# AdaLN block on one core: dense stage and experts in one block, the shared feed-forward three half batches behind the router

## The chip, the cores and the metric

The kernel runs on one core of a Trainium2 chip, as one launch. The metric is device time in microseconds, from the execution's start to its end. The engines of the core are TensorE (PE; its weight loads are listed as PEld), VectorE (DVE), ScalarE (ACT), GpSimd (POOL) and SyncE (SP), which here only starts transfers. Each has its own list of instructions, and they meet through semaphores.

## What is computed

Four batches of 1024 tokens with 128 features pass an adaptive-layernorm block: attention with 16 heads (8 causal, 8 with a window of 32), then a feed-forward of two parts. One is shared by all tokens; the other sends each token to one of 16 experts, chosen by its largest logit. The reference, cut to the second half, which the change touches:

```python
h = _layernorm(x, axis=-1) * (1 + cb) + sb
x = x + gb * _L0_ffn_ref(h, ...)

def _L0_ffn_ref(hidden_states, w_router, gate_up_proj, down_proj, w_gate, w_up, w_down):
    logits = x @ w_router.T
    _, top_idx = jax.lax.top_k(logits, 1)
    scores = jax.nn.sigmoid(logits) * mask            # mask: one-hot of top_idx
    masked_inputs = scores.T[:, :, None] * x[None, :, :]
    gate, up = jnp.split(jnp.einsum('eth,ehf->etf', masked_inputs, gate_up_proj), 2, axis=-1)
    expert_out = jnp.einsum('etf,efh->eth', up * jax.nn.silu(gate), down_proj)
    shared = jax.nn.silu(x @ w_gate.T) * (x @ w_up.T) @ w_down.T
    return shared + expert_out.sum(axis=0)
```

All of it is float32 at this point; F, the inner width, is 256.

## The kernel before

`adaln_kernel` calls `setup`, `attention` and `feed_forward`. The last has three blocks, one behind the other, each with a list of instructions for each engine: `dense`, `experts` and `combine`. No engine starts a block before all have ended the one ahead.

**`dense`** works on eight half batches of 512 tokens (four tiles of 128), in `over_halves`; half n is batch n // 2, side n % 2. The order within a half is written out by hand in each engine's `step`, and is a software pipeline: in `step` n,
- the projection of the attention's output and the residual (`copy_attn`, `turn_attn`, `copy_attnT`, `project`, `residual`) are made for half n + 2. DVE takes the layernorm's statistics there, POOL computes 1/sqrt by `pow` (L1236), and DVE normalizes (`norm`, L1383);
- POOL scales the normalized rows (`scale`, L1241) and DVE adds the shift (`make_h2`, L1392); PE transposes them (`turn_norm`) and ACT writes the modulated transposed input `h2T` (`modulate`), for half n + 1;
- the router works on half n: PE logits (L1568), DVE the chosen expert (L1435 to L1441), ACT the sigmoid (`gates`, L1302), PE the rank of each token among those of its expert (`rank`), DVE the place of each row in the sorted buffer (`place_rows`). POOL then sends 512 rows to `sorted_d` in HBM with four indirect transfers (L1271) and waits until they have landed;
- the shared feed-forward works on half n too: PE gate (L1573), ACT Silu (L1330), PE up (L1582), DVE product (L1451), PE down (L1596), DVE adds it to `x_sb` (L1466).

POOL's order in a step is `norm` for half n + 2, `scale` for half n + 2, four transfers for half n, the wait for their landing. DVE's is: choice of the expert, `make_h2`, product, `residual` for half n + 2, `place_rows`, add, `norm` for half n + 2. In the last half `place_rows` comes ahead of the product. Behind the eight steps DVE makes the table of the experts' tiles (L1480 to L1499), PE turns it (L1604), DVE copies it into `table_rows` (L1502). SP and ACT write eight blank tails each behind the experts' rows (`blank_tails`, L1204). SP waits for the experts' weights and for the tails at the end of the block.

**`experts`** runs over 48 tiles of 128 sorted rows, each of one expert. For tile c, SP loads the rows (L1646; eight buffers, the load of tile c + 8 waits until the results of tile c are stored), PE transposes them (`turn`, L1735), ACT copies (L1678), DVE copies the expert's weights (L1710), PE multiplies gate and up (L1744), ACT and DVE make silu(gate) * up (L1685, L1717), PE down (L1753), ACT copies out (L1691), POOL scatters the rows to `expert_d` (L1663). `turn` runs three tiles ahead, gate and up one tile ahead.

**`combine`** loads the experts' rows, multiplies them by the gate row, adds and stores.

## Time and profile before

| | us |
|---|---|
| three runs | 609.27, 608.21, 606.21 |
| median | 608.21 |
| profiled execution | 605.8 |
| its span, first to last instruction | 604.1 |
| mean granted TensorE clock in the span | 0.913 |
| PE busy | 497.6 (82%) |
| DVE busy | 403.3 (67%) |
| ACT busy | 317.8 (53%) |
| POOL busy | 193.2 (32%) |

Times within the span are counted from its start. Attention ends near 384 us; the dense stage runs from there to about 489, the experts to about 585, and the combination to the end. The granted clock is a share of 2.4 GHz: 1.00 is that level, 0.50 is 1.2 GHz. Matmul ends are modelled, so the start of the next instruction says more than the length of the one before.

### The profile page before, as it was taken

The numbers are of one execution on the slowest core, as the hardware profiler recorded it, in microseconds if no ns is written. First come the engines' busy times: TensorE is split into PE (matmuls) and PEld (weight loads), VectorE is DVE, ScalarE is ACT, GpSimd is POOL, SyncE is SP. The second block draws the span as 40 slices with busy tenths as digits, with TensorE's granted clock in tenths as the row PEclk, the third lists the DMA queues.
The fourth block names the chain that finished last, engine by engine and source line by source line (L and its number), as shares of the span: only waits on it lengthen the run. The fifth ranks groups of instructions, "written<-read, shape, count | busy, mean of one in ns | idle before, by whom it ended". The sixth has DMA issues, their size and how long they took to land. (4 is left out here: it accounts for less than half of the span.)

```text
span 604.1 us, 15861 instructions
## 1 busy us (share of the span) xinstructions
PE 497.6 (82%) x6076; PEld 299.1 (50%) x6076; DVE 403.3 (67%) x979; ACT 317.8 (53%) x509; POOL 193.2 (32%) x278
## 2 busy tenths in 40 slices
PE   1886869999999999999999999698787439899820
PEld 1553424453544545445454543465555238889810
DVE  6694875958778695886959810379989615555507
ACT  0667005767587585766857588355553114455510
POOL 7542870010000101000010090135656405566624
PEclk9979556999999999999999999879999859999975
DMA  7159726033331313213133000480101312322227
GB/s 182 37 183 329 216 57 145 2 76 73 75 75 21 91 39 76 73 44 79 28 78 72 5 4 1 154 264 19 36 19 32 103 39 58 85 80 80 72 63 237
DMA packets 63530, 51.36 MB, mean 85 GB/s; under 512 B 24656, under 2 KB 48208, under 8 KB 63456
## 3 DMA queue, kind: packets, MB, share of 16 engines
q1 hardware_dynamic: 57168, 43.26, 26.7%
q0 software_dynamic: 2592, 5.33, 2.9%
q10 hardware_dynamic: 3696, 1.77, 1.0%
q8 instruction: 48, 0.79, 0.6%
q14 instruction: 26, 0.21, 0.1%
HBM read 31.82 MB, written 18.12 MB: 83 GB/s over the span
## 5 line engine op out<-in xcount | busy, mean ns | idle before, releaser
L867 ACT ACTIVATE work<-psum 128x1024 f32<-128x1024 f32 (+2 forms) x224 | 187.3, 873 | 121.1 <-PE psum L988 59.3
L901 DVE TENSOR_REDUCE work<-psum 128x1 f32<-128x512 f32 (+3 forms) x320 | 179.9, 630 | 20.8 <-PE psum L1074 19.6
L1066 PE MATMUL psum<-work 56*128 56x512 bf16 (+3 forms) x384 | 101.5, 353 | 6.3 <-DVE psum L886 6.0
L1024 PE MATMUL psum<-work 128*9 128x512 f32 (+3 forms) x768 | 80.6, 493 | 0.3 <-ACT work L881 0.3
L790 POOL TENSOR_TENSOR work<-work 128x32 bf16<-128x32 f32 x16 | 4.0, 253 | 238.0 <-DVE work L907 198.4
L978 PE MATMUL psum<-work 59*128 59x512 bf16 (+3 forms) x384 | 70.3, 331 | 2.5 <-ACT work L867 2.2
L1066 PEld LDWEIGHTS psum<-work 56*128 56x128 bf16 x384 | 30.5, 96 | 78.5 <-DVE work L901 64.3
L1663 POOL DMA_INDIRECT expert_d<-work x48 | 49.9, 1040 | 45.7 <-ACT work L1691 31.4
L1744 PE MATMUL psum<-work 128*128 128x128 f32 x384 | 53.0, 283 | 0.0
L938 DVE RECIPROCAL work<-psum 128x16 f32<-128x16 f32 x32 | 8.2, 255 | 62.0 <-PE psum L1049 62.0
L1744 PEld LDWEIGHTS psum<-work 128*128 128x128 f32 x384 | 48.9, 199 | 0.0
L1071 PE MATMUL psum<-mask_qk,halves 64*128 64x128 bf16 x256 | 44.5, 232 | 0.0
L1710 DVE COPY work<-work 128x768 f32 x48 | 26.9, 560 | 23.4 <-issue 23.1
L1074 PE MATMUL psum<-mask_qk,halves 64*128 64x64 bf16 x256 | 39.8, 198 | 0.0
L1717 DVE TENSOR_TENSOR work<-psum,work 128x256 f32<-128x256 f32 x48 | 20.4, 425 | 24.1 <-PE psum L1753 15.2
L1271 POOL DMA_INDIRECT sorted_d<-work x32 | 31.7, 989 | 14.3 <-issue 8.3
L1685 ACT ACTIVATE work<-psum 128x256 f32<-128x256 f32 x48 | 18.5, 385 | 29.9 <-PE psum L1744 29.9
L988 PE MATMUL psum<-mask_kq,halves 64*128 64x128 bf16 x256 | 33.0, 216 | 0.0
L978 PEld LDWEIGHTS psum<-work 59*128 59x128 bf16 x384 | 24.6, 94 | 16.3 <-ACT work L867 10.8
L1038 PE MATMUL psum<-work 128*9 128x160 f32 (+2 forms) x576 | 30.1, 283 | 1.9 <-ACT work L881 1.3
L1003 PE MATMUL psum<-mask_lk,halves 64*128 64x320 bf16 x256 | 31.5, 300 | 0.2 <-ACT work L867 0.2
L984 PE MATMUL psum<-mask_kq,halves 64*128 64x64 bf16 x256 | 30.7, 192 | 0.0
(197 smaller groups left out, 923.8 us busy)
## 6 DMA issues: line engine op xcount, KB each, us to landing
work<-q_parts_d SPq DMA_DIRECT2D x64, 64.0 KB
work<-gate_up_dram SPq DMA_DIRECT2D x1, 4096.0 KB, 14.3
work<-sorted_d SPq DMA_DIRECT2D x48, 64.5 KB, 1.9
q_parts_d<-work SPq DMA_DIRECT2D x12, 256.0 KB, 3.8
k_parts_d<-work SPq DMA_DIRECT2D x12, 256.0 KB, 3.8
work<-q_parts_d SPq DMA_DIRECT2D x32, 96.0 KB
work<-k_parts_d SPq DMA_DIRECT2D x32, 96.0 KB
v_d<-work SPq DMA_DIRECT2D x4, 576.0 KB, 4.6
```

The costliest lines, as they stand in the source:

```text
L867: act.activation(dst, src, ACT.Exp).then_inc(s_exp, 1)
L901: dve.tensor_reduce(maxes[G][:, SIDE[h], first:first + by * (count - 1) + 1:by], bank[:, 0:count * cols].rearrange("p (c k) -> p c k", c=c ...
L978: mm = pe.matmul(bank, k_rep[u][products(f, KM), p, kb * P:(kb + 1) * P], q_rep[u][products(f, KM), p, q0:q0 + w], start=j == 0, stop=not ...
L988: mm = pe.matmul(bank[:, 0:P], masks["halves"][side(f), 1, :], masks["kq"][side(f)].rearrange("p a c -> p (a c)"), start=False, stop=True, ...
L1003: pe.matmul(psum[:, 2 * (n % 2) + f, 0:2 * BAND].rearrange("p (c q) -> p c q", c=2), masks["halves"][side(f), a, :], masks["lk"][side(f), ...
L1024: mm = pe.matmul(psum[32 * h:32 * h + VW, OUT, q0 - half * HALF:HALF], v_u[u][:, kb, h, :], probs[(s * STEPS + c) % NPROBS][:, SIDE[h], 0: ...
L1066: mm = pe.matmul(bank[:, to:to + cols], q_rep[u][products(f), p, qt * P:(qt + 1) * P], k_rep[u][products(f), p, k0:k0 + cols], start=to == ...
L1071: pe.matmul(diagonal, masks["halves"][side(f), 0, :], masks["qk"][side(f)].rearrange("p a c -> p (a c)"), start=False, stop=False, skip_gr ...
L1074: mm = pe.matmul(diagonal[:, ROWS:P], masks["halves"][side(f), 1, :], masks["qk"][side(f), 0, :], start=False, stop=True, skip_group_check ...
L1271: pool.indirect_dma_start(sorted_d[:, :], bass.IndirectOffsetOnAxis(ap=pos[c][:, t:t + 1], axis=0), rows[c][:, t, :], None).then_inc(s_sca ...
L1663: pool.indirect_dma_start(expert_d[:, :], bass.IndirectOffsetOnAxis(ap=h_in[c % 8][:, E:E + 1].bitcast(I32), axis=0), y_out[c % 4], None). ...
L1744: mm = pe.matmul(psum[:, 2 + c % 2, f * P:(f + 1) * P], w_tile[c % 4][:, f * P:(f + 1) * P], h_inT[c % 4], start=True, stop=True)
```

## The change

`dense` and `experts` no longer open blocks of their own. Each returns one function for each engine, and `feed_forward` opens a single block in which every engine runs its list of `dense` and goes on with its list of `experts`. What the end of the block guaranteed is now waited for by name: SP waits for the table, for all scatters and for all tails before it loads rows, DVE for the table and the weights, PE for the table, the placing and the last residual. The experts use PSUM banks 1 to 6 in place of 0 to 5, and their buffers lie behind those of the dense stage.

The shared feed-forward of half m is done in step m + 3 (`LATER = 3`). Steps 0 to 2 have none; steps 3 to 7 do halves 0 to 4; halves 5 to 7 follow the loop, the table being made between the add of half 4 and the product of half 5. `h2T` has five buffers. ACT issues its tails in groups of three, three and two ahead of the Silus of halves 5, 6 and 7.

```diff
+LATER = 3
-    stage, attnT, xn, h2T = part(HALF), part(HALF), part(HALF), part(HALF)
+    stage, attnT, xn = part(HALF), part(HALF), part(HALF)
+    h2T = [part(HALF) for _ in range(LATER + 2)]
...
+    def on_sync(sp):
-            blank_tails(sp, 0)
-            sp.wait_ge(s_ew, 48)
-            sp.wait_ge(s_tail, 16 * NE)
+        blank_tails(sp, range(0, NE, 2))
...
         def modulate(b, c, more):
...
-                if not isinstance(n, int) or n > 0:
-                    act.wait_ge(s_up, n)
-                act.activation(h2T, psum[:, 2, :], ACT.Identity, scale=mod_b[:, 1:2], bias=mod_b[:, 0:1])\
+            if n >= LATER + 2:
+                act.wait_ge(s_up, n - LATER - 1)
+            act.activation(h2T[n % (LATER + 2)], psum[:, 2, :], ACT.Identity, scale=mod_b[:, 1:2], bias=mod_b[:, 0:1])\
...
+    def on_scalar(act):
...
-                act.wait_ge(s_gate, n + 1)
-                act.wait_ge(s_act, n + 1)
-                act.activation(silu, psum[:, 4:6, :], ACT.Silu).then_inc(s_silu, 1)
+            if n >= LATER:
+                silu_of(n - LATER)
...
-            blank_tails(act, 1)
+        odd = range(1, NE, 2)
+        for m in range(HALVES - LATER, HALVES):
+            at = m - HALVES + LATER
+            blank_tails(act, odd[3 * at:3 * at + 3])
+            silu_of(m)
...
+    def on_vector(dve):
...
-                dve.wait_ge(s_up, n + 1)
-                dve.wait_ge(s_silu, n + 2)
-                dve.tensor_tensor(act_s, psum[:, 6:8, :], silu, ALU.mult).then_inc(s_act, 1)
+            if n >= LATER:
+                multiply(n - LATER)
...
-                x4 = tiles_of(x_sb, b, c)
-                dve.wait_ge(s_dn, n + 1)
-                dve.tensor_tensor(x4, psum[:, 0, :].rearrange("p (t e) -> p t e", t=4), x4, ALU.add).then_inc(s_x3, 1)
+            if n >= LATER:
+                add_shared(n - LATER)
...
+        for m in range(HALVES - LATER, HALVES):
+            multiply(m)
+            if m == HALVES - LATER:
+                dve.wait_ge(s_turned, 1)
+                dve.tensor_copy(table_rows, psum[0:1, 3, 0:2 * P]).then_inc(s_table, 1)
+            add_shared(m)
...
+    def on_tensor(pe):
...
-                    pe.wait_ge(s_x3, b * 2 + c + 1)
+                if n - 2 > LATER:
+                    pe.wait_ge(s_x3, n - 2 - LATER)
+                pe.wait_ge(s_attnT, n)
...
+            if n >= LATER:
+                gate_of_shared(n - LATER)
...
+            if n >= LATER:
+                up_of_shared(n - LATER)
...
+            if n >= LATER:
+                down_of_shared(n - LATER)
...
+        for m in range(HALVES - LATER, HALVES):
+            gate_of_shared(m)
+            up_of_shared(m)
+            if m == HALVES - LATER:
+                pe.wait_ge(s_columns, 1)
+                for n, column in enumerate((expert_f, row_f)):
+                    mm = pe.matmul(psum[0:1, 3, n * P:(n + 1) * P], column, ident[:, :], start=True, stop=True)
+                mm.then_inc(s_turned, 1)
+            down_of_shared(m)
...
+def experts(nc, sem, psum, ident, sorted_d, expert_d, w_all, expert, tile_row, part, ready):
...
+        sp.wait_ge(ready["table"], 1)
+        for s in ready["rows"]:
+            sp.wait_ge(s, 64 * B)
+        sp.wait_ge(ready["tails"], 16 * NE)
...
+        dve.wait_ge(ready["table"], 1)
+        dve.wait_ge(ready["weights"], 48)
...
+        pe.wait_ge(ready["added"], 2 * B)
+        pe.wait_ge(ready["placed"], 1)
+        pe.wait_ge(ready["table"], 1)
```

The helpers `silu_of`, `multiply`, `add_shared`, `gate_of_shared`, `up_of_shared` and `down_of_shared` hold the instructions of the lines taken out, for half m.

TensorE, first half of the dense stage, before, from the logits of half 0: gate and up matmuls of 512 columns stand ahead of the projection (the one on `wo_gated`) of half 2.

```order
L1568 MATMUL psum<-wr,work 128x16 x4
L1573 MATMUL psum<-work,wg 128x512 x2
L1515 MATMUL psum<-ident,work 128x128 x4
L1582 MATMUL psum<-work,wu 128x512 x2
L1537 MATMUL psum<-ident,work 128x128 x4
L1525 MATMUL psum<-wo_gated,work 128x128 x4
```

The same place in the changed kernel, from the logits of half 0 to those of half 1:

```order
L1635 MATMUL psum<-wr,work 128x16 x4
L1560 MATMUL psum<-ident,work 128x128 x4
L1582 MATMUL psum<-ident,work 128x128 x4
L1570 MATMUL psum<-wo_gated,work 128x128 x4
L1600 MATMUL psum<-work 128x64
L1601 MATMUL psum<-work 128x64
L1603 MATMUL psum<-work 128x48
L1603 MATMUL psum<-work 128x32
L1603 MATMUL psum<-work 128x16
L1635 MATMUL psum<-wr,work 128x16 x4
```

The matmuls on `wg`, `wu` and, further down, `wd_gated` are gone from this half.

TensorE, end of the dense stage, before: up and down of half 7, the table's columns (1x128), then the ends of two blocks and the first expert tiles.

```order
L1582 MATMUL psum<-work,wu 128x512 x2
L1596 MATMUL psum<-wd_gated,work 128x128 x8
L1604 MATMUL psum<-ident,work 1x128 x2
L1206 UNCONDITIONAL_BRANCH
L1728 UNCONDITIONAL_BRANCH
L1735 MATMUL psum<-ident,work 128x128 x3
L1744 MATMUL psum<-work 128x128 x4
```

The same place in the changed kernel, from up and down of half 4 on:

```order
L1616 MATMUL psum<-work,wu 128x512 x2
L1626 MATMUL psum<-wd_gated,work 128x128 x8
L1610 MATMUL psum<-work,wg 128x512 x2
L1616 MATMUL psum<-work,wu 128x512 x2
L1661 MATMUL psum<-ident,work 1x128 x2
L1626 MATMUL psum<-wd_gated,work 128x128 x8
L1610 MATMUL psum<-work,wg 128x512 x2
L1616 MATMUL psum<-work,wu 128x512 x2
L1626 MATMUL psum<-wd_gated,work 128x128 x8
L1610 MATMUL psum<-work,wg 128x512 x2
L1616 MATMUL psum<-work,wu 128x512 x2
L1626 MATMUL psum<-wd_gated,work 128x128 x8
```

Three feed-forwards now stand between the last step and the transposes of the first expert rows, which follow with no branch between.

## Rows read from the trace of the kernel before

**Rows 1.** Busy time in stretches of 10 us, all engines, granted clock, DMA
```profile
core 0: us, PE busy (x) PEld busy (x) DVE busy (x) ACT busy (x) POOL busy (x), PEclk, DMA share, GB/s
394.00:404.00 10.00, 9.22 (x32) 5.85 (x32) 7.15 (x25) 6.19 (x9) 3.54 (x7) 0.67 1.06 328
...
424.00:434.00 10.00, 8.34 (x48) 5.87 (x48) 9.04 (x35) 4.39 (x5) 5.66 (x7) 1.00 0.06 21
...
474.00:484.00 10.00, 2.72 (x20) 1.86 (x18) 4.69 (x14) 0.00 (x0) 4.96 (x6) 0.75 0.51 139
...
490.00:500.00 10.00, 7.30 (x34) 6.71 (x35) 3.44 (x7) 2.26 (x8) 0.26 (x1) 0.52 0.21 53
```

**Rows 2.** In order of time, DVE, half 0: start, length, line, idle time ahead
```profile
402.64 1.22 DVE L1451 TENSOR_TENSOR work<-psum,work 128x1024 f32<-128x1024 f32 x1 [1.70 <-PE psum L1582]
403.78 0.22 DVE L1354 COPY work<-mod_rows 128x128 f32<-128x128 f32 x1
403.97 0.69 DVE L1361 TENSOR_TENSOR x_sb<-psum,x_sb 128x512 f32<-128x512 f32 x1
...
408.22 0.69 DVE L1466 TENSOR_TENSOR x_sb<-psum,x_sb 128x512 f32<-128x512 f32 x1
```

**Rows 3.** In order of time, POOL and DVE, one round of step 1
```profile
418.38 1.05 POOL L1236 TENSOR_TENSOR work<-work 128x4 f32<-128x4 f32 x1 [2.08 <-DMA sorted_d<-work]
...
419.46 1.12 DVE L1383 TENSOR_SCALAR work<-x_sb,work 128x128 f32<-128x128 f32 x4 [0.80 <-POOL work L1236]
...
428.80 1.04 POOL L1236 TENSOR_TENSOR work<-work 128x4 f32<-128x4 f32 x1 [1.96 <-DMA sorted_d<-work]
```

**Rows 4.** In order of time, half 7, the table and the tails
```profile
468.44 1.96 PE L1573 MATMUL psum<-work,wg 128*128 128x512 f32 x4
...
470.38 1.96 PE L1582 MATMUL psum<-work,wu 128*128 128x512 f32 x4
...
472.38 1.23 DVE L1451 TENSOR_TENSOR work<-psum,work 128x1024 f32<-128x1024 f32 x1 [0.19 <-PE psum L1582]
473.11 7.86 ACTq L1204 DMA_DIRECT2D sorted_d<-blank  x8
...
473.65 1.86 PEld L1596 LDWEIGHTS psum<-wd_gated,work 128*128 128x128 f32 x16 [2.15 <-DVE work L1451]
473.65 2.05 PE L1596 MATMUL psum<-wd_gated,work 128*128 128x128 f32 x16 [1.32 <-DVE work L1451]
...
475.75 0.69 DVE L1466 TENSOR_TENSOR x_sb<-psum,x_sb 128x512 f32<-128x512 f32 x1 [2.14 <-PE psum L1596]
...
480.25 0.15 DVE L1499 TENSOR_SCALAR work<-work 128x1 f32<-128x1 f32 x1
```

**Rows 5.** In order of time, PE, gate matmuls of half 2 and what follows
```profile
417.63 1.96 PE L1573 MATMUL psum<-work,wg 128*128 128x512 f32 x4
419.43 0.60 PE L1515 MATMUL psum<-ident,work 128*128 128x128 f32 x4
```

**Rows 6.** In order of time, experts: tile 0, tile 6, stores of tiles 15, 20, 25
```profile
489.79 0.56 DVE L1710 COPY work<-work 128x768 f32 x1 [7.87 <-issue]
...
493.92 1.91 PE L1744 MATMUL psum<-work 128*128 128x128 f32 x8
...
499.74 0.96 POOL L1663 DMA_INDIRECT expert_d<-work  x1 [15.85 <-ACT work L1691]
...
506.53 1.06 PE L1744 MATMUL psum<-work 128*128 128x128 f32 x8
...
510.59 1.05 POOL L1663 DMA_INDIRECT expert_d<-work  x1 [0.40 <-issue]
...
526.39 1.15 POOL L1663 DMA_INDIRECT expert_d<-work  x1 [1.49 <-ACT work L1691]
...
534.36 1.06 POOL L1663 DMA_INDIRECT expert_d<-work  x1 [1.12 <-ACT work L1691]
...
542.20 1.04 POOL L1663 DMA_INDIRECT expert_d<-work  x1 [0.99 <-ACT work L1691]
```

More of the change, by code:

```diff
@@ L1115, in feed_forward, with _ @@
     expert, tile_row = table_rows[:, 0:ET], table_rows[:, P:P + ET]
-    behind = at[0]
-    dense(nc, sem, psum, x_sb, attn_sb, ident, mod_cols, mod_rows, dense_w, gate_up, down, sorted_d, w_all,
-          table_rows, part)
-    at[0] = behind
-    experts(nc, sem, psum, ident, sorted_d, expert_d, w_all, expert, tile_row, part)
+    *of_dense, ready = dense(nc, sem, psum, x_sb, attn_sb, ident, mod_cols, mod_rows, dense_w, gate_up, down, sorted_d,
+                             w_all, table_rows, part)
+    of_experts = experts(nc, sem, psum, ident, sorted_d, expert_d, w_all, expert, tile_row, part, ready)
+    with nc.Block() as block:
+        @block.sync
+        def _(sp):
+            of_dense[0](sp)
+            of_experts[0](sp)
+        @block.gpsimd
+        def _(pool):
+            of_dense[1](pool)
+            of_experts[1](pool)
+        @block.scalar
+        def _(act):
+            of_dense[2](act)
+            of_experts[2](act)
+        @block.vector
+        def _(dve):
+            of_dense[3](dve)
+            of_experts[3](dve)
+        @block.tensor
+        def _(pe):
+            of_dense[4](pe)
+            of_experts[4](pe)
     combine(nc, sem, x_sb, attn_sb, mod_rows, expert_d, out)
+LATER = 3
 def dense(nc, sem, psum, x_sb, attn_sb, ident, mod_cols, mod_rows, dense_w, gate_up, down, sorted_d, w_all,
@@ L1608, in experts @@
-def experts(nc, sem, psum, ident, sorted_d, expert_d, w_all, expert, tile_row, part):
+    def on_sync(sp):
+        w_e = w_all.rearrange("p (e w) -> p e w", e=NE)
+        sp.dma_start(w_e[:, :, 0:2 * F], gate_up.rearrange("e h f -> h e f")).then_inc(s_ew, 16)
+        for f in range(2):
+            sp.dma_start(w_e[:, :, 2 * F + f * E:2 * F + (f + 1) * E],
+                         down[:, f * P:(f + 1) * P, :].rearrange("e p h -> p e h")).then_inc(s_ew, 16)
+        blank_tails(sp, range(0, NE, 2))
@@ L1768, in combine @@
+    return on_sync, on_gpsimd, on_scalar, on_vector, on_tensor
 def combine(nc, sem, x_sb, attn_sb, mod_rows, expert_d, out):
```

795 lines of the change are left out of this document (392 added, 403 removed).

## The prediction

> **What bounds the kernel now.** The profiled execution took 605.8 us, 604.1 of it the span; the median of the three runs is 608.21. I work on the profiled execution and carry the difference over. I read the table of stretches first, then the order of time on each engine from the start of the dense stage (about 384 us) to the experts (489 to 580), and looked at each wait for what ended it.
>
> In the steady part of the dense stage TensorE and VectorE both look full: in 424 to 434 us PE is busy 8.34 of 10.00 us and DVE 9.04 [rows 1]. Neither sets the pace. Follow POOL's order through step 1: `pow` starts at 418.38 after 2.08 us of waiting for POOL's last scatter to land, DVE normalizes at 419.46 after waiting 0.80 us for it, and the next `pow` starts at 428.80, again behind a landing [rows 3]. So the ring is `pow`, DVE normalization, POOL's scale, four scatters, their landing, and again: 428.80 - 418.38 = 10.42 us, with DVE waiting inside it. PE and DVE work fills gaps of that ring.
>
> At the end of the stage it is otherwise. The last shared feed-forward runs from 468.44 (gate) to 475.75 (add), then DVE makes the table of expert tiles until 480.40 [rows 4]. PE does only four short matmuls after 475.7; the stretch 474 to 484 has PE busy 2.72 of 10.00 us at a granted clock of 0.75, and 490 to 500 is at 0.52 [rows 1]. The last scatters, the blank tails and the end of the block carry that pause to the first gate and up matmul of the experts, at 493.92 [rows 6]. This pause of some 18 us is what the change can fill.
>
> In the experts the pace is mostly that of the eight row buffers. The stores of tiles 0, 5, 10 and so on wait longest for ScalarE: tile 0's starts at 499.74, tile 15's at 526.39, tile 20's at 534.36, tile 25's at 542.20 [rows 6]. Five tiles take 7.84 us (the last two of these) to 8.88 (the mean of the first three rounds). So the stage's end hangs on when the first store starts.
>
> **The change, part by part.**
>
> First, the opening half. Before, DVE waits 1.70 us for the up matmuls, multiplies at 402.64, copies a scale row at 403.78 and takes the next residual at 403.97, and adds the shared rows at 408.22, ahead of the next normalization [rows 2]. The multiplication and the add leave this half: 403.78 - 402.64 = 1.14 us for the one and 0.69 for the other, 1.83 us. The wait of 1.70 us goes too if the output projection, now right behind the transposes on PE, is ready by then: in the new order nothing of 512 columns stands ahead of it. Together 3.53 us; I take 3.4, since operations that follow one another on DVE overlap by about 0.1. The bounds are 1.8 (the projection is late by all of the wait) and 3.5. The new idle time is hidden by nothing, so POOL's first scatters come earlier by the same 3.4.
>
> Second, the other two light halves. Each loses 1.83 us of DVE work, about 5.5 us of PE work, and a table load and a Silu on ACT. All of it lay beside POOL's ring of 10.42 us, where DVE already waited 0.80 us [rows 3]. Worth: nothing. The bounds are 0 and 0.8 for both together, should a ring have waited for DVE somewhere.
>
> Third, halves 3 to 7. Each does the same kinds of work as before, on inputs three halves older. The normalized input has five buffers in place of one, so ScalarE no longer waits for the up matmuls before it writes one. Zero, as long as PE keeps up. The multiplication of half 4 thus falls at 472.38 - 3.4 = 468.98 [rows 4].
>
> Fourth, the tail, which is the price. What stood three times inside the ring now stands behind it, gate, up, down in strict order, with a multiplication by DVE ahead of each down. The terms: the down matmuls start 1.27 us after the multiplication does (473.65 - 472.38), and occupy PE for 1.86 us (their weight loads) [rows 4]; gate to the next PE work is 1.80 us (417.63 to 419.43) [rows 5]; up takes 1.96 us until DVE sees it [rows 4].
> - Down of half 4 starts at 468.98 + 1.27 = 470.25. PE then has gate and up of half 5 done at 470.25 + 1.86 + 1.80 + 1.96 = 475.87.
> - DVE's table, ahead of the multiplication of half 5, ends as far behind the multiplication of half 4 as before: 480.40 - 472.38 = 8.02, so 477.00. DVE is the later one, by 1.1 us. Down of half 5: 477.00 + 1.27 = 478.27.
> - A further half costs 1.86 + 1.80 + 1.96 + 1.27 = 6.89 us. Down of half 6: 485.16; down of half 7: 492.05.
> - The last add starts 2.10 us later (475.75 - 473.65) and takes 0.69, so 494.84. DVE's first copy of expert weights (0.56 us) [rows 6] ends at 495.40, and the first gate and up of the experts starts at about 495.5, where it was 493.92.
>
> What else could be last there is not. The last scatters come 3.4 us earlier with POOL's ring. Eight tails take ScalarE 7.86 us [rows 4], about 1 us each; its last two are behind the Silu of half 6, which ends near 483, so they are issued by 485.3. That leaves 8 us and more for their landing and the first row loads. SyncE no longer crosses a block's end: the three microseconds of it are gained on a path that is not the last one, so I count nothing.
>
> Fifth, the experts start at full clock. Before, from the first gate and up to the first store were 499.74 - 493.92 = 5.82 us, at a clock of 0.52 in that stretch. At full clock tile 6 needs 510.59 - 506.53 = 4.06 us [rows 6], and tile 0 has one set of down matmuls less ahead of it (0.4). I take 3.7, between 3.6 and 4.1. First store: 495.5 + 3.7 = 499.2, against 499.74. From there the stage and the combination are as before.
>
> **Sum.** 499.2 - 499.74 = -0.5 us: the light halves give 3.4, the tail takes back the pause, and the clock gives what is left. 605.8 - 0.5 = 605.3, and on the median 608.21 - 0.5 = **607.7 us**. The bounds: +1.6 if the opening wait stays, -0.8 from the light halves, +0.4 and -0.1 from the first store, and for the tail up to 0.5 us in either direction, the spread of its handovers. Own range 606.3 to 610.2 (-1.4, +2.5).
>
> **The rivals.**
> Rival A, faster: the experts' buffers turn over faster from the start. Tile 0's store to tile 15's took 26.65 us in three rounds; at 7.84 us a round (534.36 to 542.20) it would be 23.52 [rows 6]. For it: in the new kernel all eight rows can be loaded, the weights in place and PE at full clock before the stage starts, while before the first tiles ran at 0.52. Against: the low clock touched the first round alone (tile 0's gate and up matmuls take 1.91 us, tile 6's 1.06), and the three together still took 26.65. Worth 3.13 us: 607.7 - 3.1 = **604.6**.
>
> Rival B, slower: the three light halves leave PE little to do, its clock falls to 1.2 GHz, and it is still there when the moved work arrives in half 3. The place is the gate and up matmuls of half 3. In 394 to 404 us the granted clock was 0.67 with PE busy 9.22 us, so a slow start is real [rows 1]. At the lower level a full half holds 2 x 8.34 = 16.7 us of PE work, 6.3 more than the ring. If that lasts for one half, POOL's ring waits for it: 607.7 + 6.3 = **614.0**. It decides from the point where up of half 3 is later than the multiplication wants it. Against: in half 3 PE starts its list well ahead of DVE, since it had nothing heavy before, and the first half of before came back to full clock within such a half.
>
> Rival C, slower: PE stops for 1.27 us in each half of the tail, waiting for the multiplication, and the clock falls there. In the steady part PE also stops for DVE and ScalarE in every half, and 424 to 434 shows 1.00 [rows 1]. The three last halves at 1.2 GHz would cost 3 x (1.86 + 1.80 + 1.80) = 16.4 us: 624.1.
> The Trainium skill, "TensorE: Matmul & The Clock Gate", section "A second HAM failure mode: psum-queue depth-cycling", says that short idle spells of PE between groups of matmuls can make its clock swing between its two levels, and that throughput is lost between the bursts. By it rival C would be the outcome, 624.1 where my sum is 607.7; the steady halves of this trace, with such spells and a clock of 1.00, speak against it.
>
> **How the numbers follow.** The forecast has 0.60, rival A 0.21, rival B 0.16, rival C 0.03. Likeliest: 607.7. The forecast and A hold 0.81, so the range runs from A's 604.6 less 0.8 (the light halves' bound) to the forecast's upper bound 610.2 with 0.8 more for the spread of the runs, whose highest and lowest lie 3 us apart: 603.8 to 611.0. A measurement of this kernel tells about 0.5% from no change, 3 us: 605.2 to 611.3 counts as the same. A is faster by that (0.21, and 0.01 of the forecast), B and C are slower (0.19, less 0.01 for a B cut short): 0.22, 0.60, 0.18.
>
> **What would show it.** Right: DVE's first residual behind the opening near 401.1 in place of 403.97; POOL's `pow` every 10.4 us in the light halves, DVE waiting 2 to 3 us for it; the multiplication of half 4 near 469.0; the last three multiplications near 477.0, 483.9 and 490.8; the first gate and up of the experts at 495.5 with a granted clock of 1.00 around it; the first store at 499.2. Wrong: light halves shorter than 10 us (POOL's ring was not the bound); a clock below 1.00 after the first heavy half or between 470 and 495 (B or C); a last-ending wait of SyncE for the tails or rows with PE idle before the first expert tile; rounds of five tiles near 7.8 from the start (A).

## The result, and the profile after

| | before | after |
|---|---|---|
| median (us) | 608.42 | 612.90 |
| lowest, highest | 606.21, 610.38 | 609.66, 617.97 |
| profiled execution, its span | 605.8, 604.1 | 615.6, 613.8 |
| mean granted TensorE clock | 0.913 | 0.902 |

Both medians are of seven runs; in every ratio below, executions more than 1.5% above the fastest of their kernel are left out as slow ones, of which there were none here. The ratio is 1.0096, 95% interval 1.0056 to 1.0137: the change makes the kernel slower, by about 5.8 us (the medians themselves differ by 4.5). Forecast were 607.7 and a range of 603.8 to 611.0; the measured time lies outside of it.

Five marks cut the span of each profiled execution into six pieces that leave no time out; the last column sums to the difference of the spans, 9.70 us.

| piece, us | before | after | more |
|---|---|---|---|
| start to the dense stage's first instruction (attention) | 384.34 | 388.30 | +3.96 |
| to POOL's last scatter into `sorted_d` | 98.59 | 94.90 | -3.69 |
| to the first store of the experts (the pause) | 16.81 | 22.26 | +5.45 |
| first to last store of the experts | 78.84 | 80.02 | +1.18 |
| last store to the combination's first load | 6.74 | 9.38 | +2.64 |
| combination to the end | 18.78 | 18.94 | +0.16 |

The first row is code that the change leaves alone. Over the 14 profiled executions of this study it lay between 383.9 and 388.3, whatever the kernel, so its 3.96 us are scatter of single executions. The other five rows make +5.74, close to what the ratio says. The experts' own 78.84 and 80.02 lie within what all kernels here show, 76.35 to 80.13, so I count them as scatter too. What is left to explain is -3.69, +5.45 and +2.64.

**The light halves did what was forecast.** DVE in half 0 after, in order of time, at the place of [rows 2], and POOL's `pow` from there on:

```profile
404.39 0.21 DVE L1386 COPY work<-mod_rows 128x128 f32<-128x128 f32 x1
404.53 0.68 DVE L1393 TENSOR_TENSOR x_sb<-psum,x_sb 128x512 f32<-128x512 f32 x1
```

```profile
406.96 1.39 POOL L1262 TENSOR_TENSOR work<-work 128x4 f32<-128x4 f32 x1 [3.10 <-DVE work L1405]
418.19 1.04 POOL L1262 TENSOR_TENSOR work<-work 128x4 f32<-128x4 f32 x1 [1.59 <-DMA sorted_d<-work]
428.70 1.04 POOL L1262 TENSOR_TENSOR work<-work 128x4 f32<-128x4 f32 x1 [1.56 <-DMA sorted_d<-work]
438.75 1.04 POOL L1262 TENSOR_TENSOR work<-work 128x4 f32<-128x4 f32 x1 [1.54 <-DMA sorted_d<-work]
```

Neither a product nor a wait for one stands ahead of the copy of the scale row; the residual starts 16.23 us behind the stage's start, where it was 19.63 [rows 2]. The first `pow` here starts 18.66 us behind that start, before 22.07. The next two are 11.23 and 10.51 us apart, before 11.97 and 10.42 [rows 3]; each waits for a landing, as before. Against the first `pow` of the stage (390.49 before, 394.03 after) the `pow` of half 2 comes at 15.92 and 12.93 us.

**TensorE's clock fell, and stayed down through the light halves.** The stretches after, all engines; the columns are those of [rows 1]:

```profile
402.00:412.00 10.00, 6.26 (x39) 6.02 (x38) 9.45 (x37) 3.26 (x6) 4.96 (x9) 0.67 0.68 187
412.00:422.00 10.00, 5.27 (x28) 4.60 (x28) 7.18 (x30) 2.45 (x5) 5.97 (x7) 0.50 0.08 26
422.00:432.00 10.00, 10.00 (x41) 6.51 (x40) 7.24 (x32) 5.23 (x7) 6.17 (x6) 0.66 0.09 29
432.00:442.00 10.00, 6.71 (x39) 5.55 (x39) 8.92 (x35) 2.58 (x3) 5.66 (x7) 0.83 0.08 26
464.00:474.00 10.00, 7.86 (x41) 6.05 (x42) 7.51 (x27) 3.18 (x4) 6.36 (x6) 0.83 0.10 34
474.00:484.00 10.00, 6.72 (x30) 3.48 (x28) 7.22 (x19) 1.02 (x1) 5.83 (x6) 1.00 0.40 121
484.00:494.00 10.00, 8.62 (x43) 5.69 (x44) 2.94 (x5) 1.02 (x1) 0.16 (x1) 1.00 0.15 40
494.00:504.00 10.00, 7.36 (x45) 5.27 (x44) 4.13 (x7) 2.57 (x7) 0.00 (x0) 1.00 0.18 46
```

From 412 to 422 us, in the light halves, PE was busy 5.27 us and ran at 1.2 GHz (0.50), and the first heavy half began at that level: its gate matmuls took 3.76 us, where up, after the clock had risen, took 1.88.

```profile
425.06 3.76 PE L1610 MATMUL psum<-work,wg 128*128 128x512 f32 x4
...
429.18 1.88 PE L1616 MATMUL psum<-work,wu 128*128 128x512 f32 x4
```

POOL's ring did not wait for it: its `pow` came 10.51 and 10.05 us after the one before. A second dip, in the last step of the loop (466 to 470 us at 0.60 and 0.54), did leave a mark. The down matmuls at 466.42 took 3.67 us where the next ones take 2.05, and DVE waited 1.97 us for them:

```profile
466.42 3.67 PE L1626 MATMUL psum<-wd_gated,work 128*128 128x128 f32 x16 [1.33 <-DVE work L1430]
...
470.19 0.69 DVE L1435 TENSOR_TENSOR x_sb<-psum,x_sb 128x512 f32<-128x512 f32 x1 [1.97 <-PE psum L1626]
...
474.67 1.22 DVE L1430 TENSOR_TENSOR work<-psum,work 128x1024 f32<-128x1024 f32 x1 [0.18 <-PE psum L1616]
475.95 2.05 PE L1626 MATMUL psum<-wd_gated,work 128*128 128x128 f32 x16 [1.32 <-DVE work L1430]
```

So the product of half 4 starts 86.37 us behind the stage's start. Before, the product of the last step was 88.04 behind it: PE's chain gained 1.67 us of the 3.4, while POOL's scatters gained 3.69. One step earlier the product was still 3.28 us ahead of before (76.84 against 80.12); the rest went in the last step, which took 9.53 us from product to product where before took 7.92.

**The tail is as long as its sum said.** Products of halves 5 to 7, the last scatter, the last tails, the row loads, the last add and the first expert tile, in order of time:

```profile
482.79 1.23 DVE L1430 TENSOR_TENSOR work<-psum,work 128x1024 f32<-128x1024 f32 x1
...
483.20 0.96 POOL L1297 DMA_INDIRECT sorted_d<-work  x1 [0.30 <-issue]
...
488.55 1.38 ACTq L1235 DMA_DIRECT2D sorted_d<-blank  x2
489.59 1.23 DVE L1430 TENSOR_TENSOR work<-psum,work 128x1024 f32<-128x1024 f32 x1 [2.74 <-PE psum L1616]
...
492.06 8.10 SPq L1704 DMA_DIRECT2D work<-sorted_d  x8
...
496.39 1.23 DVE L1430 TENSOR_TENSOR work<-psum,work 128x1024 f32<-128x1024 f32 x1 [2.74 <-PE psum L1616]
...
499.76 0.69 DVE L1435 TENSOR_TENSOR x_sb<-psum,x_sb 128x512 f32<-128x512 f32 x1 [2.14 <-PE psum L1626]
...
500.86 0.56 DVE L1769 COPY work<-work 128x768 f32 x1 [0.41 <-issue]
...
501.57 1.13 PE L1804 MATMUL psum<-work 128*128 128x128 f32 x8 [0.97 <-DVE work L1769]
...
505.46 0.96 POOL L1724 DMA_INDIRECT expert_d<-work  x1 [21.30 <-ACT work L1751]
```

The products are 8.12, 6.80 and 6.80 us apart (8.02 and twice 6.89 were forecast), at a clock of 1.00. The row loads start at 492.06, behind the landing of ACT's last tails, and PE takes the rows up behind the last down matmuls: it is the feed-forwards that PE's first expert tile waits for.

**The end of the block.** Between the experts' last store and the combination lies POOL's DRAIN, an instruction that stands at the end of each block. Columns: ns of it (lowest, median, highest), and when it starts. Before, at the end of the dense block (L1206) and of the experts' (L1641):

```profile
L1206 POOLq DRAIN  x1: 2677/2677/2677, 485.8 to 485.8; - x1
```

```profile
L1641 POOLq DRAIN  x1: 3975/3975/3975, 581.1 to 581.1; - x1
```

After, at the end of the only block:

```profile
L1120 POOLq DRAIN  x1: 6604/6604/6604, 588.0 to 588.0; - x1
```

The dense block issues 32 indirect transfers, the experts' block 48, the common block 80. The three lengths fit 82 ns for each and some 50 ns besides: (6604 - 2677) / 48 = 82, (3975 - 2677) / 16 = 81. After, the last DRAIN is 2.63 us longer, and the combination's first load comes 2.64 us later.

### The profile page after: what moved, and what is told of

Same layout as the page of the kernel before. It is cut to its first block and busy times, and to the rows that moved or that the text cites. A ratio compares the mean times of both kernels' runs of the same rounds, so it can differ in the third digit from the quotient of the medians.

```text
span 613.8 us, 15853 instructions
## 1 busy us (share of the span) xinstructions
PE 504.6 (82%) x6076; PEld 305.0 (50%) x6076; DVE 403.8 (66%) x979; ACT 311.4 (51%) x504; POOL 194.0 (32%) x278
## 5 line engine op out<-in xcount | busy, mean ns | idle before, releaser
L901 DVE TENSOR_REDUCE work<-psum 128x1 f32<-128x512 f32 (+3 forms) x320 | 179.9, 630 | 21.1 <-PE psum L1074 19.8
L1804 PE MATMUL psum<-work 128*128 128x128 f32 x384 | 50.8, 275 | 1.0 <-DVE work L1769 1.0
L1804 PEld LDWEIGHTS psum<-work 128*128 128x128 f32 x384 | 46.6, 192 | 1.1 <-ACT work L1738 1.1
L1769 DVE COPY work<-work 128x768 f32 x48 | 27.0, 562 | 15.8 <-issue 15.7
```

The lines of the kernel that those rows point to most:

```text
L901: dve.tensor_reduce(maxes[G][:, SIDE[h], first:first + by * (count - 1) + 1:by], bank[:, 0:count * cols].rearrange("p (c k) -> p c k", c=c ...
L1804: mm = pe.matmul(psum[:, 3 + c % 2, f * P:(f + 1) * P], w_tile[c % 4][:, f * P:(f + 1) * P], h_inT[c % 4], start=True, stop=True)
```

## The experiments

The theory (A in each expectation): the DRAIN at the end grows with the transfers of its block; three late feed-forwards overrun a pause that has room for two at most; PE's low clock keeps the chain that the tail hangs on from gaining what POOL gained. The ratio of a run is to the kernel before, timed beside it, and carries its 95% interval. Runs 1 to 4 were timed together, so were 5 to 8, 9 and 10, and 11 and 12.

**1. The DRAIN alone.** The changed kernel with one more line at the start of POOL's part in the experts:

```diff
+        pool.drain()
         over_tiles(pool, step)
```

> The changed kernel, and one drain of POOL between its dense list and its experts list, where POOL waits some 20 us for the first store anyway. Theory A (POOL's closing drain costs about 83 ns for each indirect transfer since the last one: 2.68 us after 32, 3.98 after 48, 6.60 after 80): the closing drain falls from 6.60 to 3.98 us, and the time by 2.6 us against the changed kernel, ratio to the kernel before about 1.005. Rival B (the closing drain waits for the last landing and for the other engines, and its length says nothing of the count): no change, ratio 1.010.

Measured: 611.05, ratio 1.0036 (0.9996 to 1.0075), where the change had 1.0096.

```profile
L1728 POOLq DRAIN  x1: 2677/2677/2677, 487.5 to 487.5; - x1
```

It starts 4.5 us behind the last scatter (482.95), and the pause is 22.26 us as without it. The last DRAIN is 3975 ns, and the combination starts 6.8 us behind the last store, not 9.4. What follows from these pieces: the 2.6 us are the DRAIN's, and they are to be had back while POOL waits for the experts. The ratios point the same way, but their intervals overlap. The dense stage took longer in this profile (last scatter 98.12 us behind its start, product of half 4 89.6); the clock was 0.50 in 412 to 422 and 432 to 442.

**2. The changed order in two blocks.** `feed_forward` opens a block for the dense lists and another for the experts'.

```diff
         def _(sp):
             of_dense[0](sp)
-            of_experts[0](sp)
...
+    with nc.Block() as block:
+        @block.sync
+        def _(sp):
+            of_experts[0](sp)
```

> The changed kernel with the shared feed-forward three halves late, but dense stage and experts in two blocks again. Theory A: the closing drain is 3.98 us again (-2.6), but the first row loads start only behind the last add and the end of the block, near 1 us after it instead of 8 us ahead, and the first store comes 3 to 5 us later; net +0.5 to +2.5 us against the changed kernel. Rival B (merging costs something by itself, such as fetching code or a slower end): faster than the changed kernel by 2 us or more.

Measured: 614.79, ratio 1.0095 (1.0055 to 1.0136). The DRAINs are 2677 and 3975 ns, the combination starts 6.7 us behind the last store. The pause is 28.60 us: with a block's end between, the row loads wait for the last feed-forward (first load 498.3, last product 493.13). By the pieces one block is worth 6.3 us in the pause to the late order and costs it 2.6 at the end, 3.7 in all. The first store comes 6.3 us later where A had 3 to 5. The ratios of this run and of the changed kernel, each with 2.4 us to either side, show no difference. Against run 1, timed together with it, the pieces give the whole 6.3 us, since run 1 has the short last DRAIN too; the ratios (1.0036 and 1.0095) give 3.6, with intervals that overlap. What one block saves the late order is shown by the pieces of single profiles, not by the times.

**3 and 4. One block, with the feed-forward beside the router as before.** `LATER = 0`, without and with the DRAIN of run 1.

```diff
-LATER = 3
+LATER = 0
```

> One block, but the shared feed-forward in its own step as before (LATER = 0). Theory A: the first row load starts at the landing of the last tails and rows, about 3.3 us earlier than behind the block's end, and the closing drain takes 2.6 us more: -0.7 us against the kernel before, ratio 0.999. Rival B (the loss of the changed kernel is in the merge): ratio 1.005 or more. Rival C (all of the change's loss is in the late feed-forward and the closing drain is harmless): -3.3 us, ratio 0.9945.

> As the run with one block and the feed-forward in its own step, plus the drain of POOL between the lists. Theory A: the drain of 2.68 us lies where POOL waits for the first store, the closing drain is 3.98 us, and the whole earlier start is kept: -3.3 us, ratio 0.9945. Rival B: like the run without the drain.

Measured: 607.51, ratio 0.9987 (0.9957 to 1.0018), and 605.88, ratio 0.9965 (0.9932 to 0.9997). Last DRAIN 6604 and 3975 ns. The last scatter is 99.95 and 99.67 us behind the stage's start (before 98.59), the pause 14.17 and 15.68. So the single block by itself shortens the pause of before by 2.6 us, since the DRAIN at 485.8 stood in it, and gives the 2.6 back at the end: no difference that this measurement can tell. With a DRAIN where POOL waits, some 0.35% is left, its interval just short of 1. The DRAIN is not what makes the pause of run 4 longer by 1.5 us than that of run 3: it stands from 491.5 to 494.2, and the first store, at 502.11, waits for ACT. Run 8 below has the same DRAIN in the same place and a pause of 14.15. What run 4 has and runs 3 and 8 have not is a fall of PE's clock in the last step of the loop (0.94, 0.50 and 0.71 in 468 to 474 us): a down that took 2.05 us there takes 3.54, the tails go out 1.5 us later, and the first row load starts 5.85 us behind the last scatter in place of 3.96 and 3.95.

**5. The clock.** Run 1's kernel, with matmuls whose results nobody uses at the end of PE's three light steps.

```diff
             if n >= LATER:
                 down_of_shared(n - LATER)
+            else:
+                for k in range(2):
+                    for f in range(2):
+                        pe.matmul(psum[:, 4 + 2 * k + f, :], wg[:, f * P:(f + 1) * P], h2T[n % (LATER + 2)],
+                                  start=True, stop=True)
```

> The changed kernel with POOL's drain ahead of the experts, and four matmuls of 512 columns on PE at the end of each of the three light steps; their results are used by nobody. They take the place of the feed-forward on PE and keep it from running at 1.2 GHz when halves 3 and 4 arrive. Theory A (the low clock of the light halves cost the dense stage what the opening half had gained): granted clock 1.00 from about 15 us behind the dense stage's start on, product of half 4 at 84.6 to 85.5 us behind that start (86.4 and 89.6 in the two profiles without the fillers), the whole about 608.6. Rival B (the clock cost nothing, something else in halves 2 to 4 took the time): product of half 4 still at 86.4 or later, the whole at 611. Rival C (the fillers stand in the way of the opening half on PE): the pow of half 2 later than 18.66 us behind the start, the whole at 611 or above.

Measured: 608.73, ratio 0.9993 (0.9946 to 1.0040), against 1.0036 of run 1; the intervals overlap. The product of half 4 is 85.37 us behind the stage's start (86.37 and 89.59 without fillers), the last scatter 93.90. `pow` of half 2 is at 19.02, over C's 18.66, but 12.94 us behind the stage's first `pow`, as in the changed kernel (12.93), so C falls. The same three stretches as above:

```profile
402.00:412.00 10.00, 7.20 (x38) 4.52 (x37) 9.41 (x44) 2.10 (x4) 6.31 (x6) 0.92 0.29 84
412.00:422.00 10.00, 9.75 (x44) 5.66 (x44) 7.38 (x32) 3.16 (x5) 6.01 (x7) 0.91 0.09 28
422.00:432.00 10.00, 6.90 (x41) 4.73 (x40) 7.45 (x27) 4.68 (x7) 6.06 (x7) 0.95 0.08 26
```

The fillers did lift the clock there, and the product is within what A said, but the whole is not told from run 1, and a dip remained (0.70 in 460 to 464 us). The product of half 3 is at 75.83 us (76.84 without fillers), the last step takes 9.54 us as it did without them (9.53). So the fillers may have given back about 1 us ahead of the last step, in single profiles; the last step's own loss they don't touch. That fillers are worth having is not shown.

**6 and 7. How deep may the feed-forward lag?** `LATER = 1` and `LATER = 2`, with the DRAIN of run 1. ACT's tails go in groups of three and five, or of three, three and two, with one or two Silus between, so that the last group stands behind the Silu of half 7.

> As the changed kernel with POOL's drain ahead of the experts, but the feed-forward only one half behind the router (LATER = 1), so that one feed-forward stands in the tail. Theory A (the tail's price is what three feed-forwards of 6.8 us overrun a pause of some 24.7 us between the last product of the loop and the first store; one fits into it wholly, and the gain of the opening half needs only that half 0 has no feed-forward): last product of the loop to first store 24.4 to 25.0 us as with none in the tail, pow of half 2 at 18.7 us behind the stage's start, the whole at 605.9 - 1.6 to - 3.4, 602.5 to 604.3. Rival B (each late feed-forward costs about 2 us by itself, the price is linear): last product to first store near 26.7, the whole near 605 to 606. Rival C (the opening gain needs all three light halves): the whole at 606 to 607.

> The same with LATER = 2: two feed-forwards in the tail. Theory A (a threshold): product of half 5, then table 8.0 us, down 1.3, one chain of 6.8, experts' gate and up behind the last add at about 19.6 us behind the product, 3.9 more to the first store: 23.5, under the pause of 24.7, so still hidden: 24.4 to 25.2 from the last product of the loop to the first store, the whole at 602.5 to 604.5. Rival B (linear): 28.8 from product to first store, the whole at 607 to 608. With three, the same piece took 30.8.

Measured: 602.37, ratio 0.9883 (0.9824 to 0.9942), and 601.15, ratio 0.9873 (0.9797 to 0.9950), both of four runs. The last scatter is 94.09 and 95.31 us behind the stage's start: one light half gives the gain of the opening. Both times are at or below the lower end of A's range. The pause is 17.42 and 15.94 us, against 15.68 with none late and 22.26 with three. From the last scatter the price of the tail is not linear in these two profiles, which speaks for A. Counted as the expectations have it, from the last product of the loop to the first store, it is 23.6 and 26.6, where runs 3 and 8, with none late, have 24.99 and 25.15: the second is 1.4 over A's upper figure. The reason is ACT's list. ACT's last two tails and the row loads of run 7:

```profile
482.48 1.38 ACTq L1235 DMA_DIRECT2D sorted_d<-blank  x2
...
486.01 8.09 SPq L1704 DMA_DIRECT2D work<-sorted_d  x8
```

SyncE waits 3.9 us for the last rows to land and then another 3.1 us for these tails; in run 6 it is 1.7 and then 2.5. So with one or two late it is not the feed-forward itself that the first store waits for, but the tails that stand behind a Silu of it. The same depths with all tails ahead of that Silu were not run.

**8. A DRAIN among the stores.** Run 4's kernel with one more DRAIN behind the eighth store of the experts. The expectation speaks of one behind every eighth; the tiles are written out 0 to 47 and the condition holds once, so there was one, and the times that the expectation gives are not for this kernel.

```diff
                                     y_out[c % 4], None).then_inc(s_back[c % 4], 16)
+            if c == 7:
+                pool.drain()
```

> One block with the feed-forward beside the router (LATER = 0), POOL's drain ahead of the experts, and one more drain behind every eighth of the experts' 48 stores. Theory A (a drain costs about 83 ns for each indirect transfer since the one before, wherever it stands, and beside ScalarE's pace in the experts it is hidden): drains of about 0.7 us in the loop, last store to the combination's first load 2.8 to 3.5 us in place of 6.7, stage of experts as long as before (78 us from first to last store), the whole at 605.9 - 3.4 = 602.5. Rival B (the drains in the loop hold up the stores and so the row buffers): six drains of 0.7 us on the path give 4 us back, the whole at 606 to 607. Rival C (a drain waits for the landing of what is in flight, about 2 us each): 12 us later, 615.

Measured: 604.96, ratio 0.9946 (0.9914 to 0.9978), against 0.9965 of run 4: not told apart. The last scatter and the first store, 14.15 us apart with the DRAIN ahead of the experts between them (from 486.7 to 489.4):

```profile
483.49 1.14 POOL L1297 DMA_INDIRECT sorted_d<-work  x1 [0.30 <-issue]
...
497.64 0.95 POOL L1711 DMA_INDIRECT expert_d<-work  x1 [13.01 <-ACT work L1741]
```

The DRAIN in the loop and the last one:

```profile
L1715 POOLq DRAIN  x1: 3249/3249/3249, 508.9 to 508.9; - x1
```

```profile
L1120 POOLq DRAIN  x1: 3318/3318/3318, 580.3 to 580.3; - x1
```

The last one is shorter by 657 ns, which is 82 for each of the eight transfers. The one in the loop took 3249 ns, five times what eight transfers cost elsewhere: it starts while the stores of the last microseconds are on their way, and the next store starts 3.8 us behind the one before in place of 1.4. It is listed ahead of the start of the eighth store (509.15 to 510.20), so it holds that store as well; of the 1.95 us that are left behind it, 0.66 are those of the eight transfers. That the rest is a wait for landings, as rival C has it, fits but is not shown. The cheap DRAINs here are those that start with nothing in flight.

**9 and 10. Two late, with fillers, and without the DRAIN.**

> LATER = 2 with POOL's drain ahead of the experts, as in the run e7_two_late_and_drain (601.15, profile 597.7), and four filler matmuls of 512 columns in each of the two light steps, whose results nobody uses. Theory A (PE's low clock behind light steps costs the dense stage time in some executions, and the fillers take that away): product of half 5 at 84.4 to 85.4 us behind the stage's start, all later stretches at 0.95 or more on average to 460 us, the whole at 600 to 601. Rival B (with two light steps the clock costs nothing that POOL's ring does not cover): the same time as without fillers, 601.2 to 602. Rival C (fillers of step 1 hold up the up matmuls or the projection of step 2): 602.5 or above.

> LATER = 2 in one block without the drain ahead of the experts. Theory A (the closing drain of the one block costs 83 ns for each of 80 indirect transfers, whatever the depth): closing drain 6.6 us in place of 3.98, last store to the combination's first load 9.4 in place of 6.7, all else as with the drain, the whole at 601.2 + 2.6 = 603.8. Rival B (the early drain of 2.7 us was on the path of the first store, since here the tail has less to hide it): first store earlier by up to 2 us, the whole the same as with the drain, 601 to 602.

Measured: 603.92, ratio 0.9927 (0.9898 to 0.9957), and 603.81, ratio 0.9946 (0.9919 to 0.9974). Without the DRAIN the last one is 6604 ns and the combination starts 9.4 us behind the last store, as A says; the ratios of the two runs don't tell them apart. The fillers bring nothing that shows; theory A of run 9 falls. The time is where C had it (602.5 or above), but the last scatter, at 94.61 us, is no later than without fillers (94.22 to 96.59), so nothing shows C's cause. In run 9's profile the product of half 5 was 88.24 us behind the stage's start, and the pause 20.43 us. In the last step of the loop PE's clock was 0.66 to 0.50 from 464 to 470 us, the step took 11.22 us, the last tails went out at 487.59 to 488.98 behind their Silu, and the row loads started at 491.13, 10.9 us behind the last scatter:

```profile
468.44 3.46 PE L1610 MATMUL psum<-work,wg 128*128 128x512 f32 x4
```

**11. Run 7's kernel again.**

> The same kernel as in the run e7_two_late_and_drain (LATER = 2, POOL's drain ahead of the experts), timed again since that run had only four runs and an interval of 0.9797 to 0.9950. Theory A (it is the best of the versions: the opening gain, the hidden tail and the merge without its drain): ratio to the kernel before 0.987 to 0.993, closing drain 3.98 us. Rival B (its first profile, 597.7, was a lucky one): 0.994 or above, as without the drain.

Measured: 601.70, ratio 0.9913 (0.9881 to 0.9946), twelve runs: nine at 598.61 to 604.18, three at 607.62 to 608.84, and the ratio is that of the nine. In its profile the same gate matmuls, at nearly the same time, ran at full clock, and the pause is 15.69 us:

```profile
468.45 1.96 PE L1610 MATMUL psum<-work,wg 128*128 128x512 f32 x4
```

Run 10's profile has the dip as well (0.57 and 0.50 in 466 to 470) and a pause of 21.08, but it is of that kernel's longest execution, 610.10, so it isn't leaned on here. In run 9's (605.06) the pause is 4.7 us longer than in run 11's, and the first store comes 115.04 us behind the stage's start in place of 112.28. In runs 7 and 11 the clock fell too, but a step earlier (452 to 456 and 455 to 460 us), and the last step took 8.34 us. So with two feed-forwards late the pause is 15.7 to 15.9 where PE's clock stays up in the last step, and was some 5 us longer where it fell: at this depth the kernel stands on the edge. That the three long executions of run 11 had the dip is not shown; no profile of them is on record.

**12. The tail left out.** Run 1's kernel without the feed-forwards of halves 5 to 7 (gate, Silu, up, product, down, add), so that the shared part of three half batches is missing. With the Silus gone, ACT's eight tails go out in one series.

```diff
         for m in range(HALVES - LATER, HALVES):
-            gate_of_shared(m)
-            up_of_shared(m)
...
-            down_of_shared(m)
```

> The changed kernel with POOL's drain ahead of the experts, and the feed-forwards of halves 5, 6 and 7 left out (gate, Silu, up, product, down, add; so the shared part of three half batches is missing from the output). The table, the tails and the experts are as they were. Theory A (the three feed-forwards are what the first store waits for, beyond a pause of 24.4 to 25.0 us that the table, the last scatters and the row loads make by themselves): product of half 4 to first store 24.4 to 25.0 us in place of 30.8, and the whole 5.8 to 6.4 below the 611.05 of the same kernel with them: 604.7 to 605.3. Rival B (the pause behind three light halves is longer for another reason, the tails or the row loads): 27 us or more to the first store, the whole at 607 or above.

Measured: 602.32, ratio 0.9921 (0.9878 to 0.9964), where run 1 had 1.0036: 7.0 us by the ratios, 5.8 to 6.4 were expected. Product of half 4 to first store: 24.13 us in place of 30.79 (A had 24.4 to 25.0). Last scatter, row loads and first store:

```profile
480.44 0.95 POOL L1297 DMA_INDIRECT sorted_d<-work  x1 [0.31 <-issue]
```

```profile
486.13 17.64 SPq L1698 DMA_DIRECT2D work<-sorted_d  x12
```

```profile
496.04 0.99 POOL L1718 DMA_INDIRECT expert_d<-work  x1 [14.64 <-ACT work L1746]
```

The pause is 15.60 us, as in run 4, 6.7 us less than with the three feed-forwards. Scatter to row load is 5.7 us and load to store 9.9. That is not the least: runs 3 and 8 have 14.2, their loads starting 4.0 us behind the scatter, and this profile has a fall of the clock in the last step (0.50 in 464 to 466), as run 4 has. The 6.7 us are not all the feed-forwards' own either. In run 1 the row loads start 8.9 us behind the last scatter, behind tails that stand behind Silus, so that some 3.2 us lie there, and 3.5 behind the loads.

The pieces side by side, from the profiles, with the ratios:

| kernel | late | DRAIN ahead | to last scatter | scatter to row load | pause | clock fell in last step | last DRAIN ns | ratio |
|---|---|---|---|---|---|---|---|---|
| before | 0 | block's end | 98.59 | 6.55 | 16.81 | no | 3975 | 1 |
| changed kernel | 3 | no | 94.90 | 8.86 | 22.26 | yes | 6604 | 1.0096 |
| 1 | 3 | yes | 98.12 | 8.87 | 22.26 | yes | 3975 | 1.0036 |
| 2 | 3 | block's end | 95.76 | 18.40 | 28.60 | yes | 3975 | 1.0095 |
| 3 | 0 | no | 99.95 | 3.96 | 14.17 | no | 6604 | 0.9987 |
| 4 | 0 | yes | 99.67 | 5.85 | 15.68 | yes | 3975 | 0.9965 |
| 5, fillers | 3 | yes | 93.90 | 10.81 | 23.90 | yes | 3975 | 0.9993 |
| 6 | 1 | yes | 94.09 | 7.98 | 17.42 | yes | 3975 | 0.9883 |
| 7 and 11 | 2 | yes | 95.31, 96.59 | 6.60, 6.36 | 15.94, 15.69 | no | 3975 | 0.9873, 0.9913 |
| 8 | 0 | yes, and one in the loop | 99.06 | 3.95 | 14.15 | no | 3318 | 0.9946 |
| 9, fillers | 2 | yes | 94.61 | 10.89 | 20.43 | yes | 3975 | 0.9927 |
| 10 | 2 | no | 94.22 | 11.45 | 21.08 | yes | 6604 | 0.9946 |
| 12, tail left out | 3 | yes | 95.81 | 5.69 | 15.60 | yes | 3975 | 0.9921 |

The best version is the changed kernel with one or two late feed-forwards and the DRAIN: about 1% faster than before. Which of the two depths is better isn't settled.

## Why the prediction was wrong, step by step

**The opening half (first step): right.** 3.4 us were forecast with bounds of 1.8 and 3.5; `pow` of half 2 came 3.41 us earlier against the stage's start, since the output projection was ready in time. Counted from the stage's first `pow` it is 2.99, and firmer: 15.92 to 16.59 us in the four profiles with none late, 12.92 to 12.94 in the ten others. That 3.41 meets 3.4 so closely is in part luck: the add's 0.69 us stand behind this `pow`, so the forecast's terms give 2.84 there, and all of them first count at POOL's first scatter, which came 3.59 us earlier counted from the first `pow`.

**The other two light halves (second): right within its bounds.** Worth nothing was taken, up to 0.8 allowed; the two rounds of POOL's ring took 21.74 us in place of 22.39, 0.65 less.

**Halves 3 to 7 (third): this step failed.** It was zero "as long as PE keeps up", and put the product of half 4 at 84.64 us behind the stage's start. POOL's ring kept its gain (last scatter 3.69 us earlier), but PE did not keep up in the last step, and the product came at 86.37. The step took one gain for both chains, where the tail hangs on PE's alone. Missed: 1.7 us. The size of it fits PE's clock: with none late, the last step took 7.91 or 7.92 us in the three profiles in which the clock stayed at 1.00 there (before, runs 3 and 8) and 9.54 in run 4, in which it fell; the changed kernel has 9.53. No profile with three late has the clock up in that step, so for its own order this is argued from the others. Run 5 has the product at 85.37, run 1 at 89.59.

**The tail (fourth): the working held, with small errors.** Product of half 4 to the first gate and up of the experts was 26.90 us, 26.52 forecast; the difference is an issue gap of 0.4 us ahead of DVE's first copy of weights. The last two tails were out by 489.9, not 485.3, but 15.3 us behind the product of half 4, where the forecast had 16.3: it is the stage that is later. The row loads did wait for them, and started at 492.06, but PE was still at the feed-forwards then.

**The experts' start (fifth): right.** 3.89 us from gate and up to the first store, 3.7 forecast within 3.6 to 4.1. Together the first store came 117.16 us behind the stage's start, 114.86 forecast, 115.40 before: 1.73 + 0.38 + 0.19 = 2.3 us late.

**"From there the stage and the combination are as before": this failed, and it is the largest miss.** I looked at the end of a block for SyncE only, as something that goes and may be a gain. Each block ends in a DRAIN on POOL whose length goes with its indirect transfers, and the trace of before had both, 2677 ns for 32 and 3975 ns for 48. Put one behind the other they give 6.6 us, and the later one has nothing beside it. Missed: 2.64 us. Had the sum held this term and the 1.7 us, it would have been about 612. The experts' 1.18 and the combination's 0.16 us are the rest of the profile's difference, within the spread of the kernels here.

**The rivals.** A (rounds of 7.84 us from the start) didn't come: the first rounds of five tiles took about 8.9 us each. B's mechanism was there, the first heavy half began at 1.2 GHz with a gate of 3.76 us, but its price of 6.3 us was wrong: PE's list had slack against POOL's ring, and the `pow` came 10.51 and 10.05 us apart there. C put the low clock into the tail, and it wasn't there: 1.00 from 474 to 504 us. The stops of PE of 1.3 us for the product don't pull it down by themselves. By the rule of the Trainium skill named there ("TensorE: Matmul & The Clock Gate", section "A second HAM failure mode: psum-queue depth-cycling") such stops could have made the clock swing there; the trace's tail disagrees (1.00 from 474 to 504 us, over three stops of 1.3 us). It did fall one step earlier, behind waits of PE of 1.24 and 1.33 us; why there and not in the tail isn't settled by these runs.

Beyond the steps, the sum never asked how much room the pause had. From the last scatter, 14.2 us pass anyway in one block (runs 3 and 8). One late feed-forward made it 17.4, two 15.7 to 21.1, and in these the last wait is for tails behind a Silu; with three, at 22.3 to 23.9, it is the feed-forwards. The opening gain needs only the first.

## What to carry to other kernels

Before two blocks are merged, read in the trace what each engine does at the end of the first, POOL's DRAIN above all: it isn't saved, it moves to the next end, and it costs least where POOL waits with nothing in flight. When work is shifted out of a loop into a pause, take the pause's length from the transfers that must land in it, shift no more than fits, and look at what else stands in the engines' lists behind the moved work, as the tails did here behind the Silus; the gain of an opening may need one step of lag where the change makes three. And keep the chains apart: a gain on one engine's ring is not a gain on the chain that the moved work hangs on.

## What the runs showed of the hardware

- POOL's DRAIN takes about 82 ns for each indirect transfer since its last DRAIN (2677, 3318, 3975 and 6604 ns for 32, 40, 48 and 80), the same to the nanosecond in every profile, where it starts with nothing in flight. Where the engine still has work of its own, a DRAIN is longer: 3249 ns for eight transfers around a store just issued, and 13740 ns at the end of attention, where POOL's own operations last from 348.97 to 362.72 us and the DRAIN from 349.1 to 362.8. So not every long DRAIN is one of transfers.
- TensorE's granted clock fell for 2 to 8 us in the last step of the loop (460 to 474 us) in the changed kernel and in runs 1, 2, 4, 5, 6, 9, 10 and 12; in before and in runs 3, 7, 8 and 11 it stayed at 1.00 there, though in 7 and 11 it fell one step earlier. Kernels with the same work in that step had it with and without (run 4 with, run 8 without). One such dip makes gate matmuls of 1.96 us take 3.46 and down matmuls of 2.05 take 3.54, and with two late the pause was up to 5 us longer.
- The same attention code ended between 383.9 and 388.3 us in 14 executions, more than what most of these changes are worth: profiles are to be compared from a mark behind it.
